# Softmax denominators of an attention layer: from a TensorE broadcast to a VectorE transpose and a DMA through DRAM

**Profiler page.** How to read it: one execution, slowest core, us unless ns; L and a number is a source line. 1 busy time by engine, 2 the same in 40 slices (tenths; PEclk the granted TensorE clock), 3 DMA queues, 4 the chain that set the end, 5 groups by cost and what they waited for, 6 DMA issues and landing times.

```text
span 607.9 us, 9410 instructions; the slowest of 8 cores (601.8 to 607.9 us)
## 1 busy us (share of the span) xinstructions
PE 550.9 (91%) x3320; PEld 485.0 (80%) x3320; DVE 465.0 (76%) x744; ACT 396.8 (65%) x615; POOL 372.4 (61%) x206
## 2 busy tenths in 40 slices
PE   0498976889999999999999999999988899999994
PEld 0487855678998998998998989999976778988973
DVE  4833479968989988988998988998982156577668
ACT  4233455757887787787788787788785435556554
POOL 6800000667898887897887888889799943323210
PEclk9999998989999999999999999999998979999998
DMA  8200356899987888898898899888797700000003
GB/s 229 82 2 4 135 173 155 192 191 209 198 199 184 227 212 207 217 220 195 216 215 198 215 207 219 224 210 194 181 224 163 236 1 1 1 2 2 0 1 138
DMA packets 36207, 92.39 MB, mean 152 GB/s; under 512 B 9152, under 2 KB 10816, under 8 KB 36160
## 3 DMA queue, kind: packets, MB, share of 16 engines
q1 hardware_dynamic: 36160, 91.79, 62.5%
HBM read 16.26 MB, written 8.39 MB: 41 GB/s over the span
## 4 chain that ended last, share of the span: by engine, by line
PE 74%; DVE 8%; SPq 5%; POOL 4%; DMA 3%; ACT 2%; issue 2%; DVEq 0%; ACTq 0%
PE psA L383 9%; PE psA L387 9%; PE psA L384 9%; PE psO L449 8%; PE psO L460 8%; PE psO L451 8%; PE l_ps L1057 5%; POOL pT L367 4%; PE l_ps L1047 3%; SPq L275 3%; PE l_ps L1100 2%; PE psM L387 2%; DVE cells L765 2%; PE psM L383 2%; DMA pT<-cells 2%
## 5 line engine op out<-in xcount | busy, mean ns | idle before, releaser
L367 POOL TENSOR_TENSOR pT<-pT,ph 128x1024 fp32r<-128x1024 f32 x104 | 249.3, 2411 | 126.4 <-ACT ph L586 126.4
L755 DVE TENSOR_SCALAR_CACHE_REDUCE cells<-psA 128x1024 f32<-128x1024 f32 x128 | 154.0, 1203 | 28.2 <-PE psA L387 18.4
L765 DVE STREAM_TRANSPOSE cells<-cells 128x1024 f32<-128x1024 f32 x128 | 158.1, 1235 | 4.4 <-ACT cells L542 4.3
L586 ACT ACTIVATE ph<-pT 128x1024 fp32r<-128x1024 f32 x104 | 110.2, 1060 | 71.3 <-PE psO L451 50.9
L542 ACT ACTIVATE cells<-cells,nm 128x1024 f32<-128x1024 f32 x128 | 145.6, 1138 | 8.5 <-DVE nm L760 8.5
L449 PE MATMUL psO<-ph,gT_h 128*128 128x256 f32 x512 | 129.0, 285 | 3.6 <-ACT ph L586 3.6
L451 PE MATMUL psO<-ph,gT_l 128*128 128x256 f32 x512 | 127.9, 282 | 0.0
L383 PE MATMUL psA<-phi_h,th 128*128 128x512 f32 x256 | 103.6, 405 | 12.8 <-DVE cells L755 11.3
L449 PEld LDWEIGHTS psO<-ph,gT_h 128*128 128x128 f32 x512 | 97.3, 190 | 10.2 <-ACT ph L586 5.5
L387 PE MATMUL psA<-phi_l,th 128*128 128x512 f32 x256 | 102.3, 400 | 0.0
L451 PEld LDWEIGHTS psO<-ph,gT_l 128*128 128x128 f32 x512 | 97.2, 190 | 5.2
(11 more groups left out here) (191 smaller groups left out, 819.8 us busy)
## 6 DMA issues: line engine op xcount, KB each, us to landing
pT<-cells SPq DMA_DIRECT2D x512, 128.0 KB, 3.1
cells<-in_x SPq DMA_DIRECT2D x8, 512.0 KB, 10.7
xr<-in_x SPq DMA_DIRECT2D x8, 512.0 KB, 5.4
th_d<-th_out SPq DMA_DIRECT2D x6, 512.0 KB, 2.6
th<-th_d SPq DMA_DIRECT2D x6, 512.0 KB, 5.7
x_d<-xr SPq DMA_DIRECT2D x6, 512.0 KB, 3.3
l_xs<-x_d SPq DMA_DIRECT2D x6, 512.0 KB, 9.2
out_y<-l_xs SPq DMA_DIRECT2D x3, 512.0 KB, 2.9
```

Source lines behind the costliest of these rows:

```text
L367: ins = pool.tensor_tensor(p, p.bitcast(F32), high.bitcast(F32), ALU.subtract)
L586: ins = act.activation(self.ph[:, m % 2, :, :].rearrange("p k (a q) -> p a k q", q=QB), self.turned(u, at).bitcast(F32), ACT.Copy)
L755: ts_(self.cell(n), self.score_tile(n), 1.0, None, ALU.mult, ALU.max, accum_out=self.mx[:, r % 2, c:c + 1]).then_inc(self.evaced, 1)
L765: dve.transpose(self.cell(n), self.cell(n)).then_inc(self.flipped, 1)
```

**Old kernel.**

| | us |
|---|---|
| median of 3 runs (lowest to highest) | 607.56 (606.75 to 608.71) |
| profiled execution: time, span of the slowest core | 609.67, 607.9 |
| spans of the 8 cores | 601.8 to 607.9 |
| PE / PEld busy | 550.9 (91%) / 485.0 (80%) |
| DVE / ACT / POOL busy | 465.0 (76%) / 396.8 (65%) / 372.4 (61%) |
| DMA queue q1, share of 16 engines | 62.5% |

**Task.**

```python
def _L0_conv_ref(x, cfc, theta_w, theta_b, phi_w, phi_b, g_w, g_b, out_w, out_b):
    ...
    theta = jnp.einsum('oc,ncl->nol', theta_w, s) + theta_b[None, :, None]
    phi = jnp.einsum('oc,ncl->nol', phi_w, s) + phi_b[None, :, None]
    g = jnp.einsum('oc,ncl->nol', g_w, s) + g_b[None, :, None]
    attn = jax.nn.softmax(jnp.einsum('nci,ncj->nij', theta, phi), axis=-1)
    nl = jnp.einsum('ncj,nij->nci', g, attn)
    nl = jnp.einsum('oc,ncl->nol', out_w, nl) + out_b[None, :, None]
    out = s + nl
...
x = x + _L0_conv_ref(_gn(x), ...)   # layer 0
x = x + _L1_conv_ref(_gn(x), ...)   # layer 1, linear attention
```

**Change tried.** The inverses are written with a stride into a zeroed tile inv (128 x 2 x 32), so that a VectorE transpose of 32 x 32 blocks (128 x 64 elements) brings 32 queries into one row of each block. SyncE stores these four rows into a small DRAM tensor (1 KB a unit, in pieces of 128 B), and six steps later it reads them back with a partition broadcast into rb (128 x 1 KB). The four matmuls a unit, ScalarE's copy from PSUM and VectorE's split into a high and a low part go away; the identity loses the zeros around it. The code that SyncE's loop runs gets two more DMAs a unit and their waits.

```diff
-    SUMS_AT, INV_AT, WEIGH_AT = 13, 22, 26
+    SUMS_AT, SPREAD_AT, FILL_AT, WEIGH_AT = 13, 11, 17, 26
...
-        self.dsum = sb("dsum", [P, 2, 2])
-        self.inv_h = sb("inv_h", [P, 2], F32R)
-        self.inv_l = sb("inv_l", [P, 2], F32R)
+        self.dsum = sb("dsum", [P, 2])
+        self.inv = sb("inv", [P, 2, QB])
+        self.inv_row = sb("inv_row", [P, 2, QB])
...
+    def filled(self, u):
+
+        return self.rb_filled[u % 2], 16 * (u // 2 + 1)
...
+        def store_inverse(u):
+            sp.wait_ge(self.sums, u * 3 + 3)
+            sp.dma_start(inv_d[u].rearrange("t (a q) -> a t q", q=QB), self.inv_row[0:P:QB, :, :]
+                         ).then_inc(self.inv_stored, 16)
+
+        def spread_inverse(u):
+            sp.wait_ge(self.inv_stored, 16 * (u + 1))
+            if u >= 2:
+                sp.wait_ge(self.nll_ready, u // 2)
+            sp.dma_start(self.rb[:, u % 2, :], inv_d[u].rearrange("t q -> (t q)").partition_broadcast(P)
+                         ).then_inc(self.rb_filled[u % 2], 16)
...
-        for n in range(CELLS):
+        for n in range(CELLS + UNIT_CELLS + 2):
+            u, at = divmod(n - self.SPREAD_AT, UNIT_CELLS)
+            if at == 0 and 0 <= u < UNITS:
+                store_inverse(u)
+            u, at = divmod(n - self.FILL_AT, UNIT_CELLS)
+            if at == 0 and 0 <= u < UNITS:
+                spread_inverse(u)
+            if n >= CELLS:
+                continue
             send(n)
...
-        def inverse(u):
-            pe.wait_ge(self.sums, u * 4 + 4)
-            if u >= 1:
-                pe.wait_ge(self.rb_ready, u)
-            done = KT * ((u - 1) // 2)
-            if done > 0:
-                pe.wait_ge(self.res_done, done)
-            for t in range(2):
-                at = sh.zid[:, (1 - t) * P:(3 - t) * P]
-                pe.matmul(psM[:, 0, 0:UNIT], self.inv_h[:, t:t + 1].to_broadcast([P, P]), at, start=(t == 0), stop=False)
-                ins = pe.matmul(psM[:, 0, 0:UNIT], self.inv_l[:, t:t + 1].to_broadcast([P, P]), at,
-                                start=False, stop=(t == 1))
-            ins.then_inc(self.inv_mm, 1)
...
-        def inverse_copy(u):
-            act.wait_ge(self.inv_mm, u + 1)
-            if u >= 2:
-                act.wait_ge(self.nll_ready, u // 2)
-            act.activation(self.rb[:, u % 2, :], self.psM[:, 0, 0:UNIT], ACT.Copy).then_inc(self.rb_ready, 1)
...
         def inverse_sums(u, i):
             if i == 0:
                 dve.wait_ge(self.exped, (u + 1) * UNIT_CELLS)
-                ins = dve.tensor_reduce(self.dsum[:, 0, :], self.den[:, u % 2, :, :], AX.X, ALU.add)
+                ins = dve.tensor_reduce(self.dsum[:], self.den[:, u % 2, :, :], AX.X, ALU.add)
             elif i == 1:
-                dve.wait_ge(self.sums, u * 4 + 1)
-                ins = dve.reciprocal(self.dsum[:, 1, :], self.dsum[:, 0, :])
-            elif i == 2:
-                dve.wait_ge(self.sums, u * 4 + 2)
+                dve.wait_ge(self.sums, u * 3 + 1)
+                if u == 0:
+                    dve.wait_ge(self.inv_clear, 1)
+                ins = dve.reciprocal(self.inv[:, :, 0], self.dsum[:])
+            else:
+                dve.wait_ge(self.sums, u * 3 + 2)
                 if u >= 1:
-                    dve.wait_ge(self.inv_mm, u)
-                ins = dve.tensor_copy(self.inv_h[:], self.dsum[:, 1, :])
-            else:
-                dve.wait_ge(self.sums, u * 4 + 3)
-                ins = tt(self.inv_l[:], self.dsum[:, 1, :], self.inv_h[:].bitcast(F32), ALU.subtract)
+                    dve.wait_ge(self.inv_stored, 16 * u)
+                ins = dve.transpose(self.inv_row[:].rearrange("p t q -> p (t q)"),
+                                    self.inv[:].rearrange("p t q -> p (t q)"))
             ins.then_inc(self.sums, 1)

         def weigh(u):
             dve.wait_ge(self.pv_done, u + 1)
-            dve.wait_ge(self.rb_ready, u + 1)
+            dve.wait_ge(*self.filled(u))
```

More of the change, by code:

```diff
@@ L45, in __init__ @@
         self.pr = sb("pr", [P, N_PAR])
-        self.zid = sb("zid", [P, 3 * P], F32R)
-        self.ident = self.zid[:, P:2 * P].bitcast(F32)
+        self.ident = sb("ident", [P, P])
         self.grp = sb("grp", [P, P])
@@ L199, in __init__ @@
         self.sums = sem("sums")
-        self.inv_mm = sem("inv_mm")
-        self.rb_ready = sem("rb_ready")
+        self.inv_clear = sem("inv_clear")
+        self.inv_stored = sem("inv_stored")
+        self.rb_filled = [sem(f"rb_filled{i}") for i in range(2)]
         self.weighed = sem("weighed")
@@ L244, in x1_tile, with sync @@
         return self.xr[:] if b < self.KEPT else xs[:, :, tokens(b)]
-    def sync(self, sp, x_v, wth, wph, wg, wout, par, th_d, x1_d, xs):
+    def sync(self, sp, x_v, wth, wph, wg, wout, par, th_d, x1_d, inv_d, xs):
         sh = self.sh
@@ L313, in sync @@
                 fetch_x(b + 1)
+        assert self.FILL_AT + (UNITS - 1) * UNIT_CELLS < CELLS + UNIT_CELLS + 2
         for n in range(CELLS - self.RING, CELLS):
@@ L326, in pool @@
         pool.memset(sh.omean[:], 1.0 / C).then_inc(sh.consts, 1)
-        pool.memset(sh.zid[:].bitcast(F32), 0.0).then_inc(self.const_step, 1)
+        pool.memset(sh.ident[:], 0.0).then_inc(self.const_step, 1)
         pool.memset(sh.grp[:], 1.0 / GC).then_inc(self.const_step, 1)
         pool.wait_ge(self.const_step, 2)
-        pool.affine_select(out=sh.zid[:, P:2 * P], in_=sh.ident[:], compare_op=ALU.not_equal, fill=1.0, base=0,
+        pool.affine_select(out=sh.ident[:], in_=sh.ident[:], compare_op=ALU.not_equal, fill=1.0, base=0,
                            pattern=[[-1, P]], channel_multiplier=1).then_inc(sh.consts, 1)
@@ L338, in pool @@
                            pattern=[[GC, P // GC], [0, GC]], channel_multiplier=-1).then_inc(sh.consts, 1)
+        pool.memset(self.inv[:], 0.0).then_inc(self.inv_clear, 1)
         for c in range(NCK):
@@ L463, in weigh_low @@
                 ins.then_inc(self.pv_done, 1)
-        def inverse(u):
-            pe.wait_ge(self.sums, u * 4 + 4)
-            if u >= 1:
-                pe.wait_ge(self.rb_ready, u)
-            done = KT * ((u - 1) // 2)
-            if done > 0:
-                pe.wait_ge(self.res_done, done)
-            for t in range(2):
-                at = sh.zid[:, (1 - t) * P:(3 - t) * P]
-                pe.matmul(psM[:, 0, 0:UNIT], self.inv_h[:, t:t + 1].to_broadcast([P, P]), at, start=(t == 0), stop=False)
-                ins = pe.matmul(psM[:, 0, 0:UNIT], self.inv_l[:, t:t + 1].to_broadcast([P, P]), at,
-                                start=False, stop=(t == 1))
-            ins.then_inc(self.inv_mm, 1)
         def output(b):
             pe.wait_ge(self.nlh_ready, b + 1)
-            pe.wait_ge(self.rb_ready, min(2 * b + 3, UNITS))
             if b > 0:
@@ L523, in pe @@
                 weigh_low(s - self.LEAD - 1)
-            u, at = divmod(s - self.INV_AT, UNIT_CELLS)
-            if at == 0 and 0 <= u < UNITS:
-                inverse(u)
             b, at = divmod(s - self.OUT_AT, BLOCK)
@@ L648, in act @@
                 prob_high(s - self.HIGH_LAG)
-            u, at = divmod(s - self.INV_AT - 1, UNIT_CELLS)
-            if at == 0 and 0 <= u < UNITS:
-                inverse_copy(u)
             b, at = divmod(s - self.AFFINE_AT, BLOCK)
@@ L830, in dve @@
             u, at = divmod(s - self.SUMS_AT, UNIT_CELLS)
-            if 0 <= at < 4 and 0 <= u < UNITS:
+            if 0 <= at < 3 and 0 <= u < UNITS:
                 inverse_sums(u, at)
@@ L1514, in program @@
     th_d = nc.dram_tensor("th_d", [NCK - 2, P, 2, CK], F32, kind="Internal").ap()
+    inv_d = nc.dram_tensor("inv_d", [UNITS, 2, P], F32, kind="Internal").ap()
     x1_d = nc.dram_tensor("x1_d", [NonlocalLayer.KEPT, P, KT, CK], F32, kind="Internal").ap()
@@ L1525, in _ @@
         def _(sp):
-            first.sync(sp, x_v, wth, wph, wg, wout, par, th_d, x1_d, second.xs)
+            first.sync(sp, x_v, wth, wph, wg, wout, par, th_d, x1_d, inv_d, second.xs)
             second.sync(sp, wqkv, wo, y_v)
```

**Effect.** Run time went up by 0.82%.

The changed kernel takes 612.68 us (median of 5, 612.14 to 614.75); the kernel before took 608.41 us beside it. The ratio is 1.0082, 95% interval 1.0064 to 1.0099: slower by 0.8%, where 0.9% faster was forecast (602.2 us, from 607.56) and the stated range ended at 606.5. A few runs of most kernels here are some per cent longer, at a lower granted clock on one or both groups of four cores; the ratios and the averages over cores leave them out, the medians given in us do not. The profiled execution took 614.75 us; its slowest core is core 3 with a span of 613.0 us.

A forecast was written before the change was run, and what follows sets the result against it. The prediction took TensorE's matmuls to bound the kernel from 160 to 440 us. From 607.56 us it took 6.1 for matmuls removed and added 0.7 for late sends, giving about 602.2 us, range 600.0 to 606.5.

The forecast's parts named there:

- The matmuls set the pace, and 0.47 us a unit in 13 units are worth 6.1 us: TensorE, steady steps: busy all 280 us, so removing four inverse matmuls a unit saves 0.47 us in thirteen units, 6.1 us.
- The saving is kept, and what is added on SyncE and the DMAs costs 0.7 us for late sends: SyncE and DMAs: the added work mostly fits, so only 0.7 us of the 6.1 us is taken back.
- The broadcast adds 3% to the DMAs: DMAs: the broadcast adds 128 KB to some 4.5 MB a unit, 3% more at a share of 0.88.
- SyncE's two issues mostly fit into its wait for a slot of pT: SyncE's queue: two more issues of perhaps 0.6 us a unit mostly fit into a wait of 1.4 us.
- Six steps from store to read-back, and nine until rb, the inverse sums, is used, leave room for landing: Store and broadcast: six steps from store to fill and nine until rb is used leave room for landing.
- The strongest way to the other side: SyncE: 1.2 us of issues delay sends, the ring holds up VectorE, then TensorE; about 9.5 us lost, 617 us; slower 0.08.

**Why the prediction was wrong.**

The forecast was 602.2 us; the changed kernel took 612.68, 0.8% more than the kernel before. The main cause: the DMA that replaces TensorE's work, the broadcast of the inverse sums with 128 packets of 1 KB a unit, goes through DMA engines that were 0.88 to 0.91 busy, mostly with moving the turned cells. It makes these moves land in 4.4 us and not 3.1, so a cell of the ring of eight comes free late, VectorE waits 32.0 us for free cells in 260 us (1.4 before), and TensorE waits for VectorE. Cutting the broadcast to one packet, with both DMAs still issued, brought the kernel from a ratio of 1.0082 to 0.9950, 8.0 us. The smaller part, 3.5 us, is what the two DMAs' issues, the store and one packet still cost against the kernel without both, which ran at 0.9892.

**The matmuls set the pace, and 0.47 us a unit in 13 units are worth 6.1 us.** Right, as long as nothing is added. With the matmuls gone and no DMA in their place the kernel took 602.49 us, 1.08% or 6.6 us less than before, and TensorE was busy for all of the 280 us of steady steps.

**The saving is kept, and what is added on SyncE and the DMAs costs 0.7 us for late sends.** Wrong, and the step on which the forecast fell: the two DMAs cost 11.6 us. TensorE paced the kernel with little behind it. The loop from a turned cell through SyncE's four issues and the landing back to the next evacuation had 2.4 us of its 23.6 us to spare, on average over the eight cores, and 1.6 us once the matmuls were gone; with both DMAs 0.55 us were left. When four matmuls a unit were put back on TensorE with the DMAs in place, the ratio was 1.0076, no different from the 1.0082 without them: on the slowest core, which is what counts, the pace had passed from TensorE to the sends, and the matmuls' time was worth nothing any more. On the other cores it passed only in part: the median of the eight rose from 606.8 to 609.5 us with these matmuls. The prediction added a saving on one resource to a small cost on another; it should have asked which of the two is the larger load afterwards.

**The broadcast adds 3% to the DMAs.** The bytes were about right (at 207 GB/s a unit of 23.6 us moves 4.9 MB, of which 128 KB are 2.7%), the time was mis-sized: of the 11.6 us, 8.0 go away when the broadcast is cut to one packet. Two things make it larger than its bytes. First, time on the engines does not go by bytes: a 1 KB packet of the broadcast takes 95 ns, a 4 KB packet of a cell 278 ns, so 128 KB in these 1 KB packets take 1.4 times as long as in 4 KB ones, and the packets of the cells themselves grew to 287 ns beside them. Together the engines were busy for 408.7 us and not 384.1. Part of this is the source: with 128 separate rows in DRAM read in place of one row 128 times the packets took 72 ns, by bytes about as long as the 4 KB packets, and the ratio was 1.0028, 3.3 us better. Second, at a share of 0.88 the next tenth was not cheap: the faster steps alone brought the share to 0.92 and a send's median landing from 3.1 to 3.4 us, and the broadcast to 0.98 and 4.4 us. That transfers queue behind each other there is the likely reading; no record shows the queue itself.

**SyncE's two issues mostly fit into its wait for a slot of pT.** Only in part. That wait did shrink from 14.3 to 0.6 us, but SyncE also fell behind: it began a cell's sends 2.2 us after the cell was turned with a broadcast of one packet, against 1.2 us with no new DMA and 0.9 before, and 3.5 us were lost between these two kernels. How much of that is issue time, and how much the store or the one packet, was not taken apart. SyncE's issues are not the main cause: with both DMAs issued by ScalarE, SyncE had 10.9 us of the wait left, began its sends after 0.9 us, and the kernel stayed at 1.0080; the sends then landed later instead. The Trainium skill ("DMA: Bandwidth & Descriptors", section "Issuing engines are not separate DMA queues") states that DMAs from any issuing engine end up on the same 16 DMA engines, and that another issuer saves its own issuing time alone; this run agrees, as the cells' moves took 5.0 us (median from 160 to 440 us) to land with the issues gone to ScalarE.

**Six steps from store to read-back, and nine until rb, the inverse sums, is used, leave room for landing.** Right. No product of VectorE waited for the broadcast to land.

**The strongest way to the other side: SyncE's two issues a unit delay the sends, for 617 us.** It named the right loop (late sends, a full ring, VectorE, then TensorE) but gave it the smaller of its causes, SyncE's issue time, and was given, with every other way to be slower, a chance of 0.08. The measured 612.68 us lie between this and the forecast. It deserved more: the trace of before already showed SyncE needing 2.65 us for the sends of a cell against steps of 2.95 us on average, and a DMA share of 0.88.

**What to carry to other kernels.**

Before moving work off the busiest resource, read the load of the second busiest and add to it what the change brings, with the faster pace already in: here the DMA engines went from 0.88 to 0.92 by the saving alone and to 0.98 with 128 packets a unit. Then look at what the slowed transfers feed: here a ring of buffers that had 2.4 us to spare in 23.6. Price a DMA by its packets' time on the engines and by what it delays, not by its bytes. A broadcast that reads one small DRAM row once for each partition was dear in this respect, and moving its issue to another engine did not help.

**What the runs showed of the hardware.**

Beside the cells' moves, reading one 1 KB row of DRAM 128 times in one DMA took 89 to 95 ns a packet in the four kernels that did so, and 4.5 to 5.3 us to landing on the cores of the changed kernel; 128 rows of 1 KB, 16 KB apart, took 72 ns and 3.3 to 5.0 us. Which part of the path makes the difference no run here shows. The DMA share rose by a tenth (0.88 to 0.98) while the bytes moved rose by 1.5% (207 to 210 GB/s), so here the share near 0.9 said little of the rate that was still to be had. Moving the issue of two DMAs from SyncE to ScalarE left the time where it was (ratios 1.0082 and 1.0080). The VectorE transpose of 128 x 64 fp32 took 0.24 us beside 1.23 us for 128 x 1024.
